# A decoder block on one Trainium2 core: values laid out with contiguous stationaries, keys placed earlier, three layer-norm statistics taken ahead

## The chip, the cores and the metric

One core of one Trainium2 chip runs the whole kernel. The time is the device time of one execution in microseconds (us); the time before is the median of three runs. The engines are named as the profile names them: PE (matmul, with its weight loads as a row of their own, PEld), ACT (scalar engine), DVE (vector engine), POOL (GpSimd) and SP, whose queue issues all the DMAs of this kernel.

## The reference

`x` holds 8 sequences of 256 tokens with 256 numbers each. Three residual layers follow one another, each on a layer norm of `x` without scale or shift:

```python
x = x + attn(norm(x), Wk, Wq, Wv)             # causal, one head of width 256, scores / 16
x = x + xattn(norm(x), ctx, ctx, mask, ...)   # 16 heads of width 16, 77 context rows per sequence
x = x + ffn(norm(x), ...)                     # gated shared MLP (512) + 8 routed experts (256), top 2
```

The cross attention is, for each sequence: `softmax(q k^T / 4) v` per head with `q = norm(x) Wq^T + bq`, `k = ctx Wk^T + bk`, `v = ctx Wv^T + bv`, followed by an output projection `Wo` with bias. All arithmetic is in 32-bit floating point.

## The kernel before

**Tiles.** The 2,048 tokens are 16 tiles of 128. Four tiles, that is two sequences, make a *pair*; there are four pairs (`PAIRS`), the last called `LAST`. To keep the precision of 32 bits, each matrix operand is split into a high and a low half (`hi` on ACT, `lo` on DVE or POOL), and `product` (L234) makes three matmuls for each term: high by low, low by high, high by high.

**Stages.** A setup transposes the weights and makes the keys and values of all eight sequences. Then comes the self attention of pair 0, and then a loop of three rounds (`Fori(0, PAIRS - 1)` on every engine), in which round *i* interleaves the cross attention of pair *i* with the self attention of pair *i* + 1. The cross attention of pair `LAST` follows outside the loop, and the feed-forward part runs over the four pairs. The order on every engine is written out by hand as a list of calls, and engines wait for each other by semaphores. Nothing reorders the list: an instruction that waits holds up all that stands behind it on its engine.

**Keys.** `kT` holds the keys, channels by context rows. For a matmul that treats eight heads at once, SP copies them into a block-diagonal buffer `kb`, blanked once by POOL (`blank_keys`, L343), with one DMA for each head: `load_keys(p, b)` (L277) issues eight for sequence `b` of pair `p`. `scores` (L1198) waits for them by `kb_loaded`, and for the low half of the queries, which POOL makes in `queries_lo` (L361).

**Values.** `v_dram` is a buffer in device memory. The split values are written to it in the setup, and `load_values(p, b)` (L286) reads them into the block-diagonal buffer `vb` (blanked by `blank_values`, L348), eight DMAs for each sequence. In `attend` (L1228) `vb` is the stationary operand of 30 matmuls for each sequence, 15 for each half of the output: 5 groups of 16 keys by 3 split terms, each 128 x 128 by 256 columns. The stationary is taken out of `vb` with its columns 4 elements apart:

```python
terms = [([vb[:, b, c, :, :, f, s].rearrange("p h d -> p (h d)") for s in range(2)],
          c_probT[:, f * EC + c, :]) for c in range(EC)]
```

SP's queue holds, after the loads of the inputs, the store of the values, the keys of pair 0, the values of pair 0, and in the loop the keys and the values of the next pair, first those of sequence 0 and then those of sequence 1.

**Layer norm.** `norm_stats(r, p)` (L736) makes mean and variance of four tiles on DVE (four `bn_stats`, four `bn_aggr`, one add), `rstd_of(r)` (L339) raises the variance to the power -1/2 on POOL, and `norm_apply(r, p)` (L749) on DVE makes `xn`, which PE transposes (`transpose_x`, L1140; `transpose_x1`, L1146). Each pair has one norm ahead of the self attention and one behind it (`norm_2_stats`, L796).

**The places that the prediction speaks of.** On PE, `attend(i, 0, ...)` is followed by `transpose_probs(i, 2, 0)`, which waits for both halves of the normalised probabilities of tile 2. POOL makes these in `normalise` (L365), and between the two halves its list holds `rstd_of(2 * i + 3)`:

```python
normalise(i, 2, 0)
rstd_of(2 * i + 3)
normalise(i, 2, 1)
```

`attend(i, 1, 0)` and `attend(i, 1, 1)` have `scores(i + 1, 1, 0)` between them, which waits for the exponentials (`exps`, L499, ACT) of the tile before. At the top of a round, DVE has `norm_stats(2 * i + 2, i + 1)`, then `probs_lo(i, 0, 0)`, then `norm_apply(2 * i + 2, i + 1)`. In the setup, DVE has `norm_apply(1, 0)` (the second norm of pair 0) after `norm_2_stats(0)`, and POOL has `rstd_of(1)`, `blank_keys`, `blank_values`, `queries_lo(0, 0)`, `queries_lo(0, 1)`.

Of the kernel before, what the change touches and what calls it, by code (L numbers as in the profile page):

```python
# [14 lines left out]
P = 128  # L15
# [10 lines left out]
def build(nc, x_in, ctx_in, mask_in, Wk, Wq, Wv, cWq, cbq, cWk, cbk, cWv, cbv, cWo, cbo,  # L26
# [23 lines left out]
    LN_ROUNDS = 2 * PAIRS  # L50

    with ExitStack() as ctx:
# [9 lines left out]
        class Split:  # L62
# [15 lines left out]
        neg_half = sb("neg_half", [P, TP])  # L78
# [49 lines left out]
        vr = sb("vr", [KEYS, B, HT, DK, DT, 2], F32R, raw)  # L128
# [6 lines left out]
        vb = sb("vb", [P, 2, EC, HT, DK, DT, 2], F32R, att)  # L135
# [43 lines left out]
        v_dram = nc.dram_tensor("v_dram", (B, KP, HT, DK, DT, 2), F32, kind="Internal").ap()  # L179
# [16 lines left out]
            sem(n) for n in ("ln_stats", "ln_mv", "ln_var", "ln_rstd", "xn_ready"))  # L196
        xt_done, xt_hi, xt_lo = sem("xt_done"), sem("xt_hi"), sem("xt_lo")
# [49 lines left out]
        def _(sp):  # L247
# [17 lines left out]
            for dst, w in ((s_raw1, sw1), (s_raw3, sw3), (s_raw2, sw2)):  # L265
# [4 lines left out]
            sp.dma_start(v_dram[:, KEYS:KP].rearrange("b k h d f s -> k b (h d f s)"),  # L270
                         rep(zeros[:, :], 1, [KP - KEYS, B, 2 * D])).then_inc(v_stored, 16)
# [51 lines left out]
        def _(pool):  # L323
# [15 lines left out]
            def rstd_of(r):  # L339
                pool.wait_ge(ln_var, r + 1)  # L340
                g.tensor_tensor(rstd[:, :], var_eps[:, :], neg_half[:, :], ALU.pow).then_inc(ln_rstd, 1)  # L341
# [43 lines left out]
            with pool.Fori(0, PAIRS - 1) as i:  # L385
                rstd_of(2 * i + 2)
# [3 lines left out]
                rstd_of(2 * i + 3)  # L390
# [1069 lines left out]
```

## Time and profile before

| | us |
|---|---|
| median of 3 runs | 583.67 |
| the three runs | 580.92, 583.67, 585.35 |
| the profiled execution | 584.4 |
| its span in the trace | 582.6 |
| PE busy, share of the span | 499.7 (86%) |
| DVE busy, share of the span | 310.8 (53%) |
| ACT busy, share of the span | 248.2 (43%) |
| POOL busy, share of the span | 183.8 (32%) |
| mean granted PE clock, of full speed | 0.94 |

The span is the time from the first to the last instruction of one execution; the profiled execution lies 1.8 us above it. Times in the trace count from the start of the span. The first self attention lies at about 26 to 46 us, the three rounds of the loop start near 80, 144 and 206 us, the cross attention of the last pair at 266 and the feed-forward part at about 318. A row of the trace gives the start, the duration, engine, line and operation; in square brackets stands how long the engine was idle before it and what ended that. PE's matmuls are pipelined, so that the distance between two starts, and not the duration, is what one costs in a row of them.

### The profile page before, as it was taken

The numbers are of one execution on the slowest core, as the hardware profiler recorded it, in microseconds if no ns is written. First come the engines' busy times: TensorE is split into PE (matmuls) and PEld (weight loads), VectorE is DVE, ScalarE is ACT, GpSimd is POOL, SyncE is SP. The second block draws the span as 40 slices with busy tenths as digits, with TensorE's granted clock in tenths as the row PEclk, the third lists the DMA queues.
The fourth block names the chain that finished last, engine by engine and source line by source line (L and its number), as shares of the span: only waits on it lengthen the run. The fifth ranks groups of instructions, "written<-read, shape, count | busy, mean of one in ns | idle before, by whom it ended". The sixth has DMA issues, their size and how long they took to land.

```text
span 582.6 us, 8597 instructions
## 1 busy us (share of the span) xinstructions
PE 499.7 (86%) x2926; PEld 437.9 (75%) x2926; DVE 310.8 (53%) x752; ACT 248.2 (43%) x559; POOL 183.8 (32%) x120
## 2 busy tenths in 40 slices
PE   3596468979887978796869899999999999999996
PEld 3484357868786968695748789878898789978896
DVE  0679266765677567756451549633354334633233
ACT  1273054455345435445432854424433633424431
POOL 1004521251213420351210344422543344422632
PEclk9798679989899989988778999999999999999999
DMA  7600310010001000004000300010000000010001
GB/s 229 220 1 1 104 29 13 0 24 8 15 0 21 3 21 0 15 7 136 21 0 29 117 2 1 1 36 2 1 1 20 16 0 0 0 38 0 1 2 36
DMA packets 25355, 17.01 MB, mean 29 GB/s; under 512 B 12801, under 2 KB 24177, under 8 KB 25329
## 3 DMA queue, kind: packets, MB, share of 16 engines
q1 hardware_dynamic: 25329, 16.68, 9.7%
q8 instruction: 15, 0.25, 0.2%
q14 instruction: 11, 0.09, 0.1%
HBM read 12.00 MB, written 3.41 MB: 26 GB/s over the span
## 4 chain that ended last, share of the span: by engine, by line
PE 44%; issue 24%; POOL 12%; DVE 7%; ACT 7%; SPq 3%; DMA 1%; POOLq 1%; DVEq 0%; ACTq 0%
POOL hT_lo L418 7%; PE psO L237 5%; PE psO L239 5%; PE psO L238 5%; ACT c_exp L505 4%; PE psS L238 4%; PE psS L237 4%; PE psS L239 4%; PE psE L1224 3%; POOL hT_lo L414 3%; POOL c_prob L370 2%; PE psM L237 2%; PE psS L1210 2%; PE psM L239 2%; PE psM L238 2%
## 5 line engine op out<-in xcount | busy, mean ns | idle before, releaser
L418 POOL TENSOR_TENSOR hT_lo<-act,hT_hi 128x1024 fp32r<-128x1024 f32 x32 | 77.7, 2434 | 90.3 <-ACT hT_hi L431 90.3
L370 POOL TENSOR_TENSOR c_prob<-c_exp,c_inv 128x616 f32<-128x616 f32 x32 | 43.1, 1369 | 134.6 <-DVE c_inv L823 80.3
L431 ACT ACTIVATE hT_hi<-act 128x1024 fp32r<-128x1024 f32 (+1 forms) x48 | 44.0, 917 | 66.6 <-PE psO L239 57.2
L1051 DVE SCALAR_TENSOR_TENSOR x<-psE,gate,x 128x256 f32<-128x256 f32 (+1 forms) x64 | 28.0, 479 | 70.7 <-PE psE L239 70.5
L505 ACT ACTIVATE c_exp<-psS,c_neg_max 128x77 f32<-128x77 f32 x256 | 57.6, 372 | 17.3 <-DVE c_neg_max L816 17.3
L1224 PE MATMUL psE<-ident,c_prob 128*128 128x128 f32 x160 | 30.9, 315 | 23.9 <-DVE c_probT_lo L670 17.1
L237 PE MATMUL psS<-xf_hi,e_w_lo 128*128 128x512 f32 (+1 forms) x128 | 50.5, 395 | 0.0
L238 PE MATMUL psS<-xf_lo,e_w_hi 128*128 128x512 f32 (+1 forms) x128 | 50.2, 392 | 0.0
L239 PE MATMUL psS<-xf_hi,e_w_hi 128*128 128x512 f32 (+1 forms) x128 | 49.8, 389 | 0.0
L670 DVE TENSOR_TENSOR c_probT_lo<-psE,c_probT_hi 128x512 fp32r<-128x512 f32 (+1 forms) x48 | 28.8, 599 | 32.9 <-ACT c_probT_hi L431 32.9
L431 ACT ACTIVATE c_probT_hi<-psE 128x512 fp32r<-128x512 f32 (+1 forms) x48 | 26.1, 543 | 42.0 <-PE psE L1224 42.0
L1224 PEld LDWEIGHTS psE<-ident,c_prob 128*128 128x128 f32 x160 | 20.9, 158 | 30.2 <-DVE c_probT_lo L670 29.3
L649 ACT ACTIVATE act<-psS 128x1024 f32<-128x1024 f32 x32 | 32.8, 1025 | 24.9 <-PE psS L239 23.1
L237 PE MATMUL psE<-e_w_hi,hT_lo 128*128 128x256 f32 x128 | 36.6, 286 | 4.5 <-POOL hT_lo L418 4.5
L341 POOL TENSOR_TENSOR rstd<-var_eps,neg_half 128x4 f32<-128x4 f32 x12 | 12.2, 1017 | 89.3 <-DVE var_eps L747 89.3
L1210 PE MATMUL psS<-mask_add,ident_b 128*128 128x308 bf16 x64 | 22.5, 352 | 18.0 <-ACT c_exp L505 10.3
L414 POOL TENSOR_TENSOR hT_lo<-act,hT_hi 128x512 fp32r<-128x512 f32 x16 | 21.1, 1316 | 49.2 <-ACT hT_hi L431 49.2
L239 PE MATMUL psE<-e_w_hi,hT_hi 128*128 128x256 f32 x128 | 35.8, 280 | 0.0
L238 PE MATMUL psE<-e_w_lo,hT_hi 128*128 128x256 f32 x128 | 35.8, 280 | 0.0
L239 PE MATMUL psO<-e_w_hi,hT_hi 128*128 128x256 f32 x128 | 35.8, 280 | 0.0
L237 PE MATMUL psO<-e_w_hi,hT_lo 128*128 128x256 f32 x128 | 35.8, 280 | 0.0
L238 PE MATMUL psO<-e_w_lo,hT_hi 128*128 128x256 f32 x128 | 35.8, 280 | 0.0
(213 smaller groups left out, 1462.0 us busy)
## 6 DMA issues: line engine op xcount, KB each, us to landing
e_raw<-in_L_ffn_ew SPq DMA_DIRECT2D x16, 256.0 KB, 5.1
out_x<-x SPq DMA_DIRECT2D x4, 512.0 KB, 2.9
x<-in_x SPq DMA_DIRECT2D x1, 1536.0 KB, 9.1
s_raw<-in_L_ffn_sw SPq DMA_DIRECT2D x3, 512.0 KB, 9.6
vb<-v_dram SPq DMA_DIRECT2D x64, 20.0 KB, 2.0
v_dram<-vr SPq DMA_DIRECT2D x1, 1232.0 KB
kb<-kT SPq DMA_DIRECT2D x64, 19.2 KB, 1.9
ctx_raw<-in_ctx SPq DMA_DIRECT2D x1, 616.0 KB
```

The costliest lines, as they stand in the source:

```text
L237: nc.tensor.matmul(out, ll, rh, start=start and n == 0, stop=False)
L238: nc.tensor.matmul(out, lh, rl, start=False, stop=False)
L239: last = nc.tensor.matmul(out, lh, rh, start=False, stop=stop and n == len(terms) - 1)
L370: g.tensor_tensor(c_prob[:, f, 0:KEYS, :].rearrange("p k h -> p h k"), c_exp[:, f, :, :], rep(c_inv[:, f, :], 2, [P, HT, KEYS]), ALU.mult) ...
L414: g.tensor_tensor(hT.lo[:, u, :], act32[:, u % 2, 1, :], f32(hT.hi[:, u, :]), ALU.subtract).then_inc(sh_lo, 1)
L418: g.tensor_tensor(hT.lo[:, at, :], act32[:, e % 2, :, :], f32(hT.hi[:, at, :]), ALU.subtract).then_inc(ex_lo, 1)
L431: return a.activation(out, in_, ACT.Copy, scale=scale)
L505: last = a.activation(c_exp[:, f, h, :], psS[:, 2 * f + h // HB, (h % HB) * KEYS:(h % HB) * KEYS + KEYS], ACT.Exp, bias=c_neg_max[:, f, h: ...
L649: a.activation(act32[:, e % 2, :, :], psS[:, 2 * (e % 2):2 * (e % 2) + 2, :], ACT.Gelu).then_inc(ex_act, 1)
L670: return d.tensor_tensor(out, in0, in1, ALU.subtract)
L1210: t_.matmul(out.rearrange("p (h k) -> p h k", k=KEYS), ident_b[:, :], rep(mask_add[:, t % 2, :], 1, [P, HB, KEYS]), start=True, stop=False)
L1224: last = t_.transpose(psE[:, (g - 4 * n) * P:(g - 4 * n + 1) * P], c_prob[:, f, c * KROWS:(c + 1) * KROWS, :].rearrange("p k h -> p (k h)" ...
```

## The change

1. **Values.** `vr`, `v_dram` and `vb` get the layout (high or low, then 256 channels in a row), so that a stationary of `attend` is 128 elements side by side. The keys' rows are stored by group: `v_dram` is (sequence, row in the group, group, half, channel). One DMA of `load_values` was 16 partitions of 5 runs of 64 elements (256 bytes), and is now 16 partitions of 20 runs of 16 elements (64 bytes): 320 runs where there were 80, the same 20 KB. The store of the values is five DMAs (`v_stored` counts six with the blank rows) and not one.
2. **Keys.** SP waits for three of four parts of `kT` and loads the keys of pair 0 before it stores the values. DVE makes the third part earlier. POOL blanks `kb` before it waits for the second norm.
3. **Splits.** The three `shared_weight_lo` go from DVE to POOL. The splits of the values are one instruction for two sequences instead of two.
4. **Statistics.** The first norms of pairs 1 to 3 get their statistics in the setup: `norm_stats_ahead` on DVE (12 `bn_stats`, 12 `bn_aggr`, one add) after the queries of pair 0, and `rstd_ahead` on POOL (one power over 12 columns). In the loop `norm_stats` and the first `rstd_of` go, and `norm_apply_ahead` stands at the top of the round, ahead of `probs_lo(i, 0, 0)`.

The diff, cut to its core:

```diff
-        vr = sb("vr", [KEYS, B, HT, DK, DT, 2], F32R, raw)
+        vr = sb("vr", [KEYS, B, 2, D], F32R, raw)
-        vb = sb("vb", [P, 2, EC, HT, DK, DT, 2], F32R, att)
+        vb = sb("vb", [P, 2, EC, 2, D], F32R, att)
-        v_dram = nc.dram_tensor("v_dram", (B, KP, HT, DK, DT, 2), F32, kind="Internal").ap()
+        v_dram = nc.dram_tensor("v_dram", (B, KROWS, EC, 2, D), F32, kind="Internal").ap()
+        V_STORES = EC + 1
...
-            sp.wait_ge(v_hi_c, B // 2)
-            sp.wait_ge(v_lo_c, B // 2)
-            sp.dma_start(v_dram[:, 0:KEYS].rearrange("b k h d f s -> k b (h d f s)"),
-                         f32(vr[:, :, :, :, :, :]).rearrange("k b h d f s -> k b (h d f s)")).then_inc(v_stored, 16)
...
-                    sp.dma_start(f32(vb[h:P:HT, b, :, h, :, :, :]).rearrange("p c d f s -> p c (d f s)"),
-                                 v_dram[2 * p + b].rearrange("(c k) h d f s -> k c h (d f s)", k=KROWS)[:, :, h, :]
+                    sp.dma_start(f32(vb[h:P:HT, b]).rearrange("p c s (f h d) -> p (c s f) h d", f=DT, d=DK)[:, :, h, :],
+                                 v_dram[2 * p + b].rearrange("k c s (f h d) -> k (c s f) h d", f=DT, d=DK)[:, :, h, :]
                                  ).then_inc(vb_loaded[b], 16)
             sp.wait_ge(blank, 1)
-            sp.wait_ge(k_lo, 4)
+            sp.wait_ge(k_lo, 3)
             load_keys(0, 0)
             load_keys(0, 1)
+            sp.wait_ge(v_hi_c, B // 2)
+            sp.wait_ge(v_lo_c, B // 2)
+            for c in range(EC):
+                k0, k1 = c * KROWS, min((c + 1) * KROWS, KEYS)
+                sp.dma_start(v_dram[:, 0:k1 - k0, c].rearrange("b k s d -> k b (s d)"),
+                             f32(vr[k0:k1]).rearrange("k b s d -> k b (s d)")).then_inc(v_stored, 16)
...
+            def rstd_ahead():
+                pool.wait_ge(ln1_var, 1)
+                g.tensor_tensor(rstd1[:, :], var_eps1[:, :], neg_half[:, :], ALU.pow).then_inc(ln1_rstd, 1)
...
             rstd_of(0)
+            blank_keys()
+            shared_weight_lo(0)
+            shared_weight_lo(1)
+            shared_weight_lo(2)
             rstd_of(1)
-            blank_keys()
             blank_values()
+            rstd_ahead()
             queries_lo(0, 0)
...
             with pool.Fori(0, PAIRS - 1) as i:
-                rstd_of(2 * i + 2)
                 normalise(i, 1, 0)
...
+            def norm_apply_ahead(p):
+                dve.wait_ge(ln1_rstd, 1)
+                for t in range(TP):
+                    at = TP * (p - 1) + t
+                    last = d.tensor_scalar(xn[:, t, :], x[:, TP * p + t, :], mv1[:, bass.ds(at, 1), 0],
+                                           rstd1[:, bass.ds(at, 1)], ALU.subtract, ALU.mult)
+                last.then_inc(xn_ready, 1)
...
             queries(0, 1)
+            dve.wait_ge(ld_x, 16)
+            norm_stats_ahead()
             shift(0, 0, 0)
...
             with dve.Fori(0, PAIRS - 1) as i:
-                norm_stats(2 * i + 2, i + 1)
+                norm_apply_ahead(i + 1)
                 probs_lo(i, 0, 0)
-                norm_apply(2 * i + 2, i + 1)
...
-                terms = [([vb[:, b, c, :, :, f, s].rearrange("p h d -> p (h d)") for s in range(2)], c_probT[:, f * EC + c, :]) for c in range(EC)]
+                terms = [([vb[:, b, c, s, f * P:f * P + P] for s in range(2)], c_probT[:, f * EC + c, :]) for c in range(EC)]
```

On POOL, in the setup, this stands before (`zeros` and the masks are past; `qT_lo` is the low half of the queries of pair 0, two instructions; `x<-x,bo_rep` is the output bias):

```order
L341 TENSOR_TENSOR rstd<-var_eps,neg_half 128x4 [waits ln_var,consts]
L341 TENSOR_TENSOR rstd<-var_eps,neg_half 128x4 [waits ln_var]
L346 MEMSET kb 128x4928 [waits ctxT_done,w_lo]
L351 MEMSET vb 128x5120 [waits v_biased,k_lo]
L363 TENSOR_TENSOR qT_lo<-q,qT_hi 128x512 [waits q_hi] x2
L359 TENSOR_TENSOR x<-x,bo_rep 128x1024 [waits ld_small,xn_ready]
```

and this stands there now:

```order
L350 TENSOR_TENSOR rstd<-var_eps,neg_half 128x4 [waits ln_var,consts]
L364 MEMSET kb 128x4928 [waits ctxT_done,w_lo]
L359 TENSOR_TENSOR s_w_lo<-s_raw,s_w_hi 128x1024 [waits sw_hi] x3
L350 TENSOR_TENSOR rstd<-var_eps,neg_half 128x4 [waits ln_var]
L369 MEMSET vb 128x5120 [waits v_biased,k_lo]
L354 TENSOR_TENSOR rstd<-var_eps,neg_half 128x12 [waits ln1_var]
L381 TENSOR_TENSOR qT_lo<-q,qT_hi 128x512 [waits q_hi] x2
L377 TENSOR_TENSOR x<-x,bo_rep 128x1024 [waits ld_small,xn_ready]
```

The blanking of `kb` and the three splits have moved ahead of the second `rstd`, and the power over 12 columns now stands between the blanking of `vb` and the two `qT_lo`.

On SP, from the last load of an input to the first loads of the values, this stands before (`kb<-kT` and `vb<-v_dram` are one DMA for each head, 16 for the two sequences):

```order
L266 DMA s_raw<-in_L_ffn_sw 128x4x256
L270 DMA v_dram<-zeros 3x8x512 [waits setup_pool]
L274 DMA v_dram<-vr 77x8x512 [waits v_lo_c,v_hi_c]
L282 DMA kb<-kT 16x4x77 [waits k_lo,blank]
L282 DMA kb<-kT 16x4x77 x15
L290 DMA vb<-v_dram 16x5x64 [waits v_stored,blank]
L290 DMA vb<-v_dram 16x5x64 x15
```

and this now:

```order
L273 DMA s_raw<-in_L_ffn_sw 128x4x256
L277 DMA v_dram<-zeros 3x8x512 [waits setup_pool]
L284 DMA kb<-kT 16x4x77 [waits k_lo,blank]
L284 DMA kb<-kT 16x4x77 x15
L303 DMA v_dram<-vr 16x8x512 [waits v_lo_c,v_hi_c]
L303 DMA v_dram<-vr 16x8x512 x3
L303 DMA v_dram<-vr 13x8x512
L292 DMA vb<-v_dram 16x20x16 [waits v_stored,blank]
L292 DMA vb<-v_dram 16x20x16 x15
```

The 16 DMAs of the keys have moved ahead of the store of the values, the store is five DMAs, and a DMA of the values has 20 runs of 16 elements in place of 5 of 64.

On DVE, at the top of a round, this stands before (rows named ISA compute addresses; `stats`, `mv` and `var_eps` are the statistics, `c_probT_lo` is `probs_lo(i, 0, 0)`):

```order
L739 BN_STATS stats<-x 128x6
L741 ISA
L734 MEMSET wait_carrier 128x1 [waits ln_stats]
L744 BN_AGGR mv<-stats 128x2 x4
L747 TENSOR_SCALAR var_eps<-mv 128x4 [waits ln_mv]
L827 ISA
L670 TENSOR_TENSOR c_probT_lo<-psE,c_probT_hi 128x4x128 [waits et_hi]
L752 TENSOR_SCALAR xn<-x,mv,rstd 128x256 [waits ln_rstd]
L752 TENSOR_SCALAR xn<-x,mv,rstd 128x256 x3
```

and this now:

```order
L774 ISA [waits ln1_rstd]
L774 ISA
L774 TENSOR_SCALAR xn<-x,mv1,rstd1 128x256
L774 ISA x2
L774 TENSOR_SCALAR xn<-x,mv1,rstd1 128x256
L774 ISA x2
L774 TENSOR_SCALAR xn<-x,mv1,rstd1 128x256
L774 ISA x2
L774 TENSOR_SCALAR xn<-x,mv1,rstd1 128x256
L856 ISA
L688 TENSOR_TENSOR c_probT_lo<-psE,c_probT_hi 128x4x128 [waits et_hi]
```

The statistics are gone from ahead of `c_probT_lo`, and the four instructions that make `xn`, which stood behind it, are ahead of it, each with two address instructions. PE's list of calls is the same in both.

## Rows read from the trace of the kernel before

**Rows 1.** Instructions on the tile vb: ns min/median/max, first and last start.

```profile
L238 PEld LDWEIGHTS psO<-c_probT_lo,vb x80: 329/329/341, 108.4 to 312.2; 128*128 128x128 f32 x80
```

**Rows 2.** Instructions on the tile kb, a weight load of contiguous columns.

```profile
L238 PEld LDWEIGHTS psS<-kb,qT_hi x64: 187/190/337, 71.0 to 283.4; 128*128 128x128 f32 x64
```

**Rows 3.** Chain that ended last, first round: start, us on the chain, what.

```profile
94.95 0.12 PE psM L239
...
108.21 0.51 PE psO L237
108.72 0.23 PE psO L238
...
115.49 0.44 PE psE L1224 x4
...
127.06 0.21 PE psO L237
```

**Rows 4.** Timeline of POOL during the first attend of round 0.

```profile
111.99 1.01 POOL L341 TENSOR_TENSOR rstd<-var_eps,neg_half 128x4 f32<-128x4 f32 x1 [3.99 <-DVE var_eps L747]
112.97 1.38 POOL L370 TENSOR_TENSOR c_prob<-c_exp,c_inv 128x616 f32<-128x616 f32 x1
```

**Rows 5.** Timeline of ACT around the second attend of round 0.

```profile
132.74 3.57 ACT L505 ACTIVATE c_exp<-psS,c_neg_max 128x77 f32<-128x77 f32 x16 [1.28 <-DVE c_neg_max L816]
140.42 0.60 ACT L431 ACTIVATE oT_hi<-psO 128x512 fp32r<-128x512 f32 x1 [4.11 <-PE psO L239]
```

**Rows 6.** Timeline of DVE at the top of round 1.

```profile
144.24 1.39 DVE L739 BATCH_NORM_STATS2 stats<-x 128x6 f32 x4
...
146.20 0.69 DVE L670 TENSOR_TENSOR c_probT_lo<-psE,c_probT_hi 128x512 fp32r<-128x512 f32 x1
147.39 1.38 DVE L752 TENSOR_SCALAR xn<-x,mv,rstd 128x256 f32 x4 [0.50 <-POOL rstd L341]
```

**Rows 7.** Timeline of ACT at the top of round 1.

```profile
145.08 0.60 ACT L431 ACTIVATE c_probT_hi<-psE 128x512 fp32r<-128x512 f32 x1 [0.61 <-PE psE L1224]
```

**Rows 8.** Timeline of ACT during the first attend of pair LAST.

```profile
285.03 3.57 ACT L505 ACTIVATE c_exp<-psS,c_neg_max 128x77 f32<-128x77 f32 x16 [2.02 <-DVE c_neg_max L816]
291.62 0.60 ACT L431 ACTIVATE c_probT_hi<-psE 128x512 fp32r<-128x512 f32 x1 [3.02 <-PE psE L1224]
```

**Rows 9.** Timeline of PE: first matmul of the last attend.

```profile
305.69 0.51 PE L237 MATMUL psO<-c_probT_hi,vb 128*128 128x256 f32 x1 [0.93 <-DVE c_probT_lo L670]
```

**Rows 10.** Timeline of PE: the first scores of pair 0.

```profile
70.80 0.42 PE L1210 MATMUL psS<-mask_add,ident_b 128*128 128x308 bf16 x1 [7.73 <-DMA kb<-kT]
```

**Rows 11.** Timeline of DVE in the setup.

```profile
49.92 4.76 DVE L752 TENSOR_SCALAR xn<-x,mv,rstd 128x256 f32<-128x256 f32 x4
...
63.11 0.75 DVE L807 SCALAR_TENSOR_TENSOR q<-psM,bq_col,q_scale 128x512 f32<-128x512 f32 x1 [0.79 <-PE psM L239]
```

**Rows 12.** Timeline of POOL in the setup.

```profile
48.41 1.01 POOL L341 TENSOR_TENSOR rstd<-var_eps,neg_half 128x4 f32<-128x4 f32 x1 [25.29 <-DVE var_eps L747]
49.37 4.21 POOL L346 MEMSET kb<- 128x4928 f32 x1
...
64.60 1.26 POOL L363 TENSOR_TENSOR qT_lo<-q,qT_hi 128x512 fp32r<-128x512 f32 x1 [0.27 <-ACT qT_hi L431]
65.82 2.34 POOL L359 TENSOR_TENSOR x<-x,bo_rep 128x1024 f32<-128x1024 f32 x1
```

**Rows 13.** Timeline of SP's queue in round 0.

```profile
115.66 5.82 SPq L290 DMA_DIRECT2D vb<-v_dram  x8
121.73 6.54 SPq L282 DMA_DIRECT2D kb<-kT  x8
```

**Rows 14.** Windows of all engines: busy us (count) of each, granted clock, DMA.

```profile
126.60:130.00 3.40, 3.40 (x17) 3.08 (x15) 1.53 (x3) 1.35 (x3) 2.66 (x3) 0.50 0.10 17
147.10:150.50 3.40, 3.40 (x16) 3.13 (x16) 1.98 (x5) 0.60 (x1) 0.25 (x1) 0.50 0.12 23
```

**Rows 15.** Timeline of PE ahead of the first of these stretches.

```profile
125.55 0.54 PE L1224 MATMUL psE<-ident,c_prob 128*128 128x128 f32 x3 [2.10 <-POOL c_prob L370]
```

More of the change, by code:

```diff
@@ L50, in build @@
     LN_ROUNDS = 2 * PAIRS
+    OWN_STATS = 1 + PAIRS
     with ExitStack() as ctx:
@@ L77, in build @@
         rstd = sb("rstd", [P, TP])
-        neg_half = sb("neg_half", [P, TP])
+        neg_half = sb("neg_half", [P, NT - TP])
+        stats1 = sb("stats1", [P, NT - TP, 6])
+        mv1 = sb("mv1", [P, NT - TP, 2])
+        var_eps1 = sb("var_eps1", [P, NT - TP])
+        rstd1 = sb("rstd1", [P, NT - TP])
         wait_carrier = sb("wait_carrier", [P, 1])
@@ L196, in build @@
             sem(n) for n in ("ln_stats", "ln_mv", "ln_var", "ln_rstd", "xn_ready"))
+        ln1_stats, ln1_mv, ln1_var, ln1_rstd = (sem(n) for n in ("ln1_stats", "ln1_mv", "ln1_var", "ln1_rstd"))
         xt_done, xt_hi, xt_lo = sem("xt_done"), sem("xt_hi"), sem("xt_lo")
@@ L340, in rstd_of, with shared_weight_lo @@
                 pool.wait_ge(ln_var, r + 1)
-                g.tensor_tensor(rstd[:, :], var_eps[:, :], neg_half[:, :], ALU.pow).then_inc(ln_rstd, 1)
+                g.tensor_tensor(rstd[:, :], var_eps[:, :], neg_half[:, 0:TP], ALU.pow).then_inc(ln_rstd, 1)
+            def rstd_ahead():
+                pool.wait_ge(ln1_var, 1)
+                g.tensor_tensor(rstd1[:, :], var_eps1[:, :], neg_half[:, :], ALU.pow).then_inc(ln1_rstd, 1)
+            def shared_weight_lo(n):
+                w, raw_w = ((s_w1, s_raw1), (s_w3, s_raw3), (s_w2, s_raw2))[n]
+                pool.wait_ge(sw_hi, n + 1)
+                g.tensor_tensor(w.lo[:, :, :], raw_w[:, :, :], f32(w.hi[:, :, :]), ALU.subtract).then_inc(sw_lo, 1)
             def blank_keys():
@@ L401, in _ @@
             normalise(LAST, 2, 0)
-            rstd_of(LN_ROUNDS)
+            rstd_of(OWN_STATS)
             normalise(LAST, 2, 1)
@@ L461, in context_values_hi @@
                 act.wait_ge(v_biased, j + 1)
-                for b in (2 * j, 2 * j + 1):
-                    last = copy(vr[:, b, :, :, :, 0].rearrange("k h d f -> k f h d"),
-                                v32[:, b, :].rearrange("k (f h d) -> k f h d", f=DT, d=DK))
-                last.then_inc(v_hi_c, 1)
+                copy(vr[:, 2 * j:2 * j + 2, 0, :], v32[:, 2 * j:2 * j + 2, :]).then_inc(v_hi_c, 1)
             def shared_weight_hi(n):
@@ L720, in context_values_lo @@
                 dve.wait_ge(v_hi_c, j + 1)
-                for b in (2 * j, 2 * j + 1):
-                    last = sub(vr[:, b, :, :, :, 1].rearrange("k h d f -> k f h d"),
-                               v32[:, b, :].rearrange("k (f h d) -> k f h d", f=DT, d=DK),
-                               f32(vr[:, b, :, :, :, 0]).rearrange("k h d f -> k f h d"))
-                last.then_inc(v_lo_c, 1)
-            def shared_weight_lo(n):
-                w, raw_w = ((s_w1, s_raw1), (s_w3, s_raw3), (s_w2, s_raw2))[n]
-                dve.wait_ge(sw_hi, n + 1)
-                sub(w.lo[:, :, :], raw_w[:, :, :], f32(w.hi[:, :, :])).then_inc(sw_lo, 1)
+                two = slice(2 * j, 2 * j + 2)
+                sub(vr[:, two, 1, :], v32[:, two, :], f32(vr[:, two, 0, :])).then_inc(v_lo_c, 1)
             def carry():
@@ L747, in norm_stats, with norm_stats_ahead @@
                 d.tensor_scalar(var_eps[:, :], mv[:, :, 1], EPS, None, ALU.add).then_inc(ln_var, 1)
+            def norm_stats_ahead():
+                for t in range(NT - TP):
+                    last = d.bn_stats(stats1[:, t, :], x[:, TP + t, :])
+                last.then_inc(ln1_stats, 1)
+                dve.wait_ge(ln1_stats, 1)
+                for t in range(NT - TP):
+                    last = d.bn_aggr(mv1[:, t, :], stats1[:, t, :])
+                last.then_inc(ln1_mv, 1)
+                dve.wait_ge(ln1_mv, 1)
+                d.tensor_scalar(var_eps1[:, :], mv1[:, :, 1], EPS, None, ALU.add).then_inc(ln1_var, 1)
+            def norm_apply_ahead(p):
[5 more added lines that the diff above has]
+                last.then_inc(xn_ready, 1)
             def norm_apply(r, p):
@@ L855, in _ @@
             context_keys_lo(1)
+            context_keys_lo(2)
             mixed_lo(0, 0)
```

32 lines of the change are left out of this document (14 added, 18 removed).

## The prediction

> **What bounds the kernel now.** I began with the busy shares in the table above: PE has 86%, DVE, the next, 53%, so a stage can gain where PE's own work gets shorter, as far as the next engine lets it. The list of instructions by tile then shows one kind of weight load unlike the others: those out of `vb` take 329 ns [rows 1], those of other 128 x 128 operands about 190 [rows 2]. The chain that ended last gives what this costs in a row of matmuls of 256 columns: 0.23 us from one to the next out of `vb`, 0.12 out of contiguous stationaries [rows 3]. All 30 matmuls of the first attend lie on that chain, from 108.21 to 115.49. Last I read the engines' timelines around the attends, at the top of a round and in the setup, to see what is late once PE is not.
>
> **Attend, the first of a round.** I take the step of four elements for the cause of the 329 ns, since only these loads have it, and give the new stationaries the step of 0.12. That is 0.11 x 30 = 3.4 us less for each sequence. The ends of this price are 0 and 3.4; I take 3.4, as the contiguous loads of this size show it. Of this, however, the first attend of a round keeps only 1.0. It would end at 112.1, and PE's next instruction needs the second half of `normalise(i, 2, ...)`. On POOL this stands behind `rstd`, which starts at 111.99 when DVE's second statistics are there; the half runs from 112.97 to 114.35 [rows 4]. None of that depends on the attend. So PE goes on at about 114.5 in place of 115.5, and a wait that the slow weight loads had hidden comes into the open. Three rounds: -3.0.
>
> **Attend, the second of a round.** ACT takes its result at 140.42 after an idle time of 4.11 [rows 5]. Counted back from there stand 15 matmuls (3.5), scores (eight matmuls of 308 columns at 0.14, by the 0.12 of 256: 1.1) and 15 matmuls (3.5), so it begins near 132.2. The scores in the middle wait for the first eight exponentials, which end at 132.74 + 3.57 / 2 = 134.5 [rows 5]. Now the first half ends at 134.0, PE waits 0.5, does the scores to 135.7 and the second half (1.8) to 137.5. With 0.1 for the hand-over ACT gets the result 2.8 earlier, within its idle time. Projection, addition and the next scores follow it. Three rounds: -8.4.
>
> **Statistics at the top of a round.** Before, DVE spent 144.24 to 146.20 on them ahead of `probs_lo` [rows 6]. Its other input, ACT's high half, was ready at 145.08 + 0.60 [rows 7], so only 0.5 is on the path. Now the 1.38 of `xn` [rows 6] stands there, with eight address instructions, and ends about when the high half is there. The sum is between a gain of 0.5 and a loss of 0.3 if those cost 0.1 each. I take a gain of 0.3, as the address instructions between the four old statistics show no cost. It counts in the two rounds that begin behind another; the last pair has no such statistics. Together: -0.6.
>
> **The last pair.** Its first attend could be 3.4 shorter, but ACT is busy with exponentials until 288.60, and now takes PE's next result at 291.62 [rows 8]: -3.0. The second starts at 305.69 [rows 9] with nothing but PE behind it: -3.4. Together: -6.4.
>
> **The setup.** The keys no longer wait behind the values, so PE's wait of 7.73 for them [rows 10] goes. So does most of the 4.76 of the second `xn` [rows 11], which runs while POOL blanks `kb` [rows 12]: elsewhere it takes 1.38 [rows 6], hence 3.4 less, and the queries of pair 0 are there at 63.86 - 3.4 = 60.5 [rows 11]. But what is late next is on POOL. `qT_lo` now stands behind `rstd_ahead`, which waits for `norm_stats_ahead`, which DVE starts only after the queries. By one set of four, 1.96 [rows 6], twelve tiles take at most 5.9; I take 5.5, as the gaps come once. POOL's power takes 1.01 for 4 columns [rows 12]; if that were all fixed, 12 cost 1.0, if all by column, 3.0. A plain operation over 512 columns takes 1.26 [rows 12], so little of the 1.01 is fixed: I take 2.6. Then come two `qT_lo`, 1.26 each. The first scores start at 60.5 + 5.5 + 2.6 + 2.5 = 71.1, where they started at 70.80 [rows 10]. The gain of the setup is spent in POOL's queue: +0.3, between -1.3 and +0.7.
>
> **At nothing.** Three splits on POOL at 2.34 each [rows 12], 7.0, and the blanking of `kb`, 4.21, fall into its idle time of 25.29 ahead of the second `rstd` [rows 12]; uncovered they would cost 11.2. The five stores have until the loop starts at 80, the first values until the first attend at 108.21. In the loop SP's eight DMAs of values take 5.82, and then the keys of the other sequence 6.54 [rows 13]; the next round needs those at about 140.7, three behind the end of its second attend, so there is room unless the short runs cost several times as much (below).
>
> **Sum.** -3.0 - 8.4 - 0.6 - 6.4 + 0.3 = -18.1 against the profiled execution of 584.4, which is 0.7 above the median of 583.67 and within the three runs. Taken off the median this gives 565.6; I say 566.0.
>
> **Rivals.**
>
> *The clock takes more.* Two stretches of a round stand at a granted clock of 0.50 [rows 14], the lower of the two levels (1.2 and 2.4 GHz); PE waits 2.10 right ahead of the first [rows 15]. The new wait, 112.1 to 114.5, is as long. Behind it stand 4 transposes (0.44 [rows 3]), scores (1.1) and 12 more transposes (1.3), 2.9 us; at half clock a matmul of 256 columns steps by 0.21 in place of 0.12 [rows 3], so this costs up to 2.0, three times. At half clock a contiguous attend gains only 0.02 a step on the 0.23: if those of the last pair fall there, 5.0 of their 6.4 go. Against it: the attends just ahead are denser in matmuls than they were. 565.6 + 6.0 + 5.0 = 576.6. Chance 0.13.
>
> *The clock gives some back.* If the two stretches at 0.50, 3.4 us each [rows 14], ran at full clock, because PE's waits fall otherwise, they would shrink to about 1.9: 1.5 x 2 x 3 = 9.0. That gives 556.6. Chance 0.12.
>
> *Slower: the 64-byte runs.* The mechanism is SP's queue. The keys of the second sequence stand behind eight DMAs of values, now 0.73 each (5.82 / 8) [rows 13]. With d for each they land about 112.1 + 8 d + 6.5 + 2, the 2 a guess for the last one's way, against a need at 140.7; it decides from d = 2.5. At four times as long, as there are four times the runs, d = 2.9 and a round loses 3.2: 575. At five times a round loses 9: 592, slower than before. For it: the runs are 320 in place of 80. Against it: the keys' DMAs have 64 runs and take 0.82 (6.54 / 8) [rows 13], more than those with 80, so the time doesn't go by their number. The Trainium skill (DMA: Bandwidth & Descriptors, the table at its top) sets 512 bytes as the least transfer for the full rate; both layouts miss it, the new one by more, and this rival is what that would do here. Chance of any loss 0.07, of a slower kernel 0.04.
>
> *The change doesn't do what it says.* If the 329 ns come from something other than the step, the attends stay as they are, and the setup and the statistics leave 583.4. Only a comparison of unlike matmuls speaks against it. In the Trainium skill (TensorE: Matmul & The Clock Gate, LDWEIGHTS) a load's time is its number of columns over 1.2, in ns, 107 for 128 columns; by that rule the layout changes nothing and the time is this rival's. The rows disagree: loads of 128 columns stand at 329 and at 190 ns. Chance 0.06.
>
> **How the numbers follow.** The forecast has 0.62; with 1.3 and 0.7 either way in the setup and a few half-clock stretches more or fewer at 1.5 to 2 each, its own range is 560 to 572. The first two rivals widen this to 556 and 577; what is left out is the two last rivals, the outer half of the others, and little more. A measurement of this kernel tells about 1%, 5.8 us, from no change, so faster is below 577.8. Faster: 0.62, and 0.09 of the first rival, 0.12, 0.04 of the third, together 0.87. Same: 0.04 of the first, 0.05 of the last, 0.09. Slower: 0.04.
>
> **What would show it.** Weight loads out of `vb` near 190 ns and 0.12 between their matmuls; after the first attend of a round a wait of PE for POOL's `c_prob` of 2 us or more; the wait for `kb` gone and one for `qT_lo` in its place, with the power over 12 columns between 1.0 and 3.0; rounds some 4 us shorter; eight DMAs of values still near 6 us. The prediction is wrong if the loads stay at 329, if PE waits for `kb` inside the loop, or if the granted clock stands at 0.50 for longer than before.

## The result and the profile after

Measured on the same chip, the changed kernel takes 560.91 us (median of 4 runs, 560.15 to 561.93), the kernel before 583.52 (4 runs). The ratio is 0.9617, 95% interval 0.9576 to 0.9658. The forecast was 566.0, its range 556 to 577. The profiled execution took 561.93 us with a span of 560.1, so 22.5 less than the span of before, where the prediction's sum was 18.1.

The instructions on the tile `vb` (ns min/median/max, first and last start) answer [rows 1]:

```profile
L245 PEld LDWEIGHTS psO<-c_probT_lo,vb x80: 187/188/330, 106.4 to 288.4; 128*128 128x128 f32 x80
...
L245 PE MATMUL psO<-c_probT_lo,vb x80: 278/279/415, 106.5 to 288.6; 128*128 128x256 f32 x80
```

The median load fell from 329 to 188 ns; what is left at 330 lies in stretches at half clock. The timeline of POOL during the first attend of round 0 answers [rows 4]:

```profile
110.03 1.02 POOL L350 TENSOR_TENSOR rstd<-var_eps,neg_half 128x4 f32<-128x4 f32 x1 [3.97 <-DVE var_eps L757]
111.02 1.30 POOL L388 TENSOR_TENSOR c_prob<-c_exp,c_inv 128x616 f32<-128x616 f32 x1
```

and the timeline of PE at its end, and in the middle of the second attend:

```profile
109.65 0.28 PE L245 MATMUL psO<-c_probT_lo,vb 128*128 128x256 f32 x1
109.77 0.28 PE L246 MATMUL psO<-c_probT_hi,vb 128*128 128x256 f32 x1
112.38 0.66 PE L1250 MATMUL psE<-ident,c_prob 128*128 128x128 f32 x4 [2.33 <-POOL c_prob L388]
...
131.21 0.31 PE L1236 MATMUL psS<-mask_add,ident_b 128*128 128x308 bf16 x1 [0.62 <-ACT c_exp L523]
```

The matmuls of the attend start 0.12 apart, where [rows 3] had 0.23. PE is through with them near 110.0 and stands still until POOL's second half is done: the wait that the slow loads had covered. In the second attend it stands for the exponentials, 0.62 where 0.5 was forecast.

ACT takes each attend's result as `oT_hi`, at once when PE has it, so the starts of these eight rows cut the run into stages. The timeline of ACT, these rows alone, two for each pair; the second row answers [rows 5]:

```profile
110.08 0.60 ACT L452 ACTIVATE oT_hi<-psO 128x512 fp32r<-128x512 f32 x1 [4.35 <-PE psO L246]
134.32 0.60 ACT L452 ACTIVATE oT_hi<-psO 128x512 fp32r<-128x512 f32 x1 [1.44 <-PE psO L246]
165.30 0.60 ACT L452 ACTIVATE oT_hi<-psO 128x512 fp32r<-128x512 f32 x1 [4.36 <-PE psO L246]
189.49 0.60 ACT L452 ACTIVATE oT_hi<-psO 128x512 fp32r<-128x512 f32 x1 [1.44 <-PE psO L246]
220.46 0.60 ACT L452 ACTIVATE oT_hi<-psO 128x512 fp32r<-128x512 f32 x1 [4.36 <-PE psO L246]
247.05 0.60 ACT L452 ACTIVATE oT_hi<-psO 128x512 fp32r<-128x512 f32 x1 [1.44 <-PE psO L246]
272.75 0.59 ACT L452 ACTIVATE oT_hi<-psO 128x512 fp32r<-128x512 f32 x1
288.99 0.60 ACT L452 ACTIVATE oT_hi<-psO 128x512 fp32r<-128x512 f32 x1 [4.35 <-PE psO L246]
```

The same eight rows of the kernel before start at 115.53, 140.42, 176.94, 201.81, 238.32, 263.16, 292.11 and 313.05. With the first scores (70.80 before, 68.94 now) and the spans, that makes the ledger below; the forecast's terms are divided at the same points (a first attend ends 3.4 earlier, and PE then waits all but 1.0 of that away).

| stage | before | after | moved | forecast |
|---|---|---|---|---|
| start to the first scores | 70.80 | 68.94 | -1.9 | +0.3 |
| to the end of the first attend | 44.73 | 41.14 | -3.6 | -3.4 |
| first to second attend, rounds 0 and 1 | 24.89, 24.87 | 24.24, 24.19 | -1.3 | -0.8 |
| the same, round 2 | 24.84 | 26.59 | +1.8 | -0.4 |
| second attend to the next round's first, two | 36.52, 36.51 | 30.98, 30.97 | -11.1 | -7.4 |
| second attend of round 2 to the end | 319.44 | 313.05 | -6.4 | -6.4 |

At the top of round 1 the timelines of DVE and of ACT answer [rows 6, 7]:

```profile
138.34 1.38 DVE L774 TENSOR_SCALAR xn<-x,mv,rstd 128x256 f32 x4
139.64 0.68 DVE L688 TENSOR_TENSOR c_probT_lo<-psE,c_probT_hi 128x512 fp32r<-128x512 f32 x1
```

```profile
138.99 0.60 ACT L452 ACTIVATE c_probT_hi<-psE 128x512 fp32r<-128x512 f32 x1 [0.62 <-PE psE L1250]
```

The low half starts 0.05 after the high half is done: the statistics are off its path, and the address instructions around `xn` show no cost.

The windows of all engines (length, then busy us and count of PE, PEld, DVE, ACT, POOL, then the granted clock, DMA share, GB/s) answer [rows 14]:

```profile
118.30:121.70 3.40, 3.40 (x9) 2.63 (x8) 2.56 (x5) 2.04 (x10) 1.81 (x2) 0.50 0.17 29
139.20:142.60 3.40, 2.22 (x18) 2.12 (x19) 1.81 (x4) 0.98 (x2) 0.00 (x0) 1.00 0.24 25
```

The stretch at half clock behind the first attend has a successor in round 0, the one at the top of the round has none: the same work stands at full clock. From the first attend's start to the last one's end the granted clock is 0.50 for 37 us in the trace of before, and for 20 in this one.

The setup, on PE, DVE and POOL, answers [rows 10 to 12]:

```profile
68.94 0.44 PE L1236 MATMUL psS<-mask_add,ident_b 128*128 128x308 bf16 x1 [10.71 <-POOL qT_lo L381]
```

```profile
50.38 1.39 DVE L781 TENSOR_SCALAR xn<-x,mv,rstd 128x256 f32<-128x256 f32 x4
...
55.07 1.28 DVE L688 TENSOR_TENSOR vr<-v,vr 77x512 fp32r<-77x512 f32 x2
...
58.27 0.75 DVE L836 SCALAR_TENSOR_TENSOR q<-psM,bq_col,q_scale 128x512 f32<-128x512 f32 x1 [0.63 <-PE psM L246]
58.94 4.01 DVE L761 BATCH_NORM_STATS2 stats<-x 128x6 f32<-128x256 f32 x12
62.98 0.91 DVE L765 BATCH_NORM_AGGREGATE mv<-stats 128x2 f32<-128x6 f32 x12
```

```profile
64.17 2.27 POOL L354 TENSOR_TENSOR rstd<-var_eps,neg_half 128x12 f32<-128x12 f32 x1 [6.33 <-DVE var_eps L768]
66.41 2.48 POOL L381 TENSOR_TENSOR qT_lo<-q,qT_hi 128x512 fp32r<-128x512 f32 x2
```

PE's wait for the keys is gone, and a longer one for `qT_lo` is in its place. SP's timeline in round 0 answers [rows 13]; eight DMAs of 64-byte runs take 5.72 where they took 5.82:

```profile
110.23 5.72 SPq L292 DMA_DIRECT2D vb<-v_dram  x8
116.20 5.89 SPq L284 DMA_DIRECT2D kb<-kT  x8
```

### The profile page after: what moved, and what is told of

It reads as the page before. It is cut to its first block, busy times and chain, and to the rows that moved or that the text cites. A ratio compares the mean times of both kernels' runs of the same rounds, so it can differ in the third digit from the quotient of the medians.

```text
span 560.1 us, 8594 instructions
## 1 busy us (share of the span) xinstructions
PE 469.4 (84%) x2926; PEld 406.1 (73%) x2926; DVE 301.7 (54%) x740; ACT 246.8 (44%) x555; POOL 190.2 (34%) x121
## 4 chain that ended last, share of the span: by engine, by line
PE 35%; issue 30%; POOL 17%; DVE 7%; ACT 7%; SPq 2%; DMA 1%; POOLq 1%; DVEq 0%; ACTq 0%
POOL hT_lo L439 7%; ACT c_exp L523 4%; POOL c_prob L388 4%; PE psS L244 3%; PE psS L245 3%; PE psS L246 3%; POOL hT_lo L435 3%; PE psE L1250 3%; PE psO L244 2%; PE psO L246 2%; PE psO L245 2%; PE psM L244 2%; PE psM L245 2%; PE psM L246 2%; PE psE L244 2%
## 5 line engine op out<-in xcount | busy, mean ns | idle before, releaser
L1250 PE MATMUL psE<-ident,c_prob 128*128 128x128 f32 x160 | 29.5, 303 | 29.8 <-DVE c_probT_lo L688 16.6
L1250 PEld LDWEIGHTS psE<-ident,c_prob 128*128 128x128 f32 x160 | 19.7, 152 | 37.1 <-DVE c_probT_lo L688 27.9
L1236 PE MATMUL psS<-mask_add,ident_b 128*128 128x308 bf16 x64 | 21.0, 327 | 24.0 <-POOL qT_lo L381 12.1
L1077 DVE SCALAR_TENSOR_TENSOR x<-psO,gate,x 128x256 f32<-128x256 f32 (+1 forms) x64 | 28.0, 479 | 14.0 <-PE psO L246 13.9
```

The lines of the kernel that those rows point to most:

```text
L1077: last = d.scalar_tensor_tensor(x[:, TP * c + t, :], psY[n][:, (t % 2) * D:(t % 2 + 1) * D], gate[:, t, e:e + 1], x[:, TP * c + t, :], ALU ...
L1250: last = t_.transpose(psE[:, (g - 4 * n) * P:(g - 4 * n + 1) * P], c_prob[:, f, c * KROWS:(c + 1) * KROWS, :].rearrange("p k h -> p (k h)" ...
```

## The experiments

Each ratio below is to the kernel before, run on the same chip.

**The layout alone.** The kernel before, with the new `vr`, `vb` and `v_dram`, their stores, loads and stationaries; keys, statistics and POOL's order stay:

```diff
...
-        vb = sb("vb", [P, 2, EC, HT, DK, DT, 2], F32R, att)
+        vb = sb("vb", [P, 2, EC, 2, D], F32R, att)
...
```

> The kernel before with the contiguous values alone (store, loads, stationaries); keys, statistics and POOL's order as before. By the terms of the prediction: 3 x 1.0 for the first attends, 3 x 2.8 for the second ones, 6.4 in the last pair, so 583.5 - 17.8 = 565.7 us, with weight loads out of vb near 188 ns. If the stretches at half clock that fell away in the loop come with the layout too, it is 561 to 563. If instead they come with the statistics ahead, the time stays near 566 and the number of stretches in the loop as before. If the step is not the cause: 583.

567.55 us (4 runs), ratio 0.9766 (0.9721 to 0.9811), loads at 188 ns. The stage from the first attend's end to the last one's takes 179.2 in this trace and 178.9 in the changed kernel's (197.5 before): there the layout brings nearly all of it by itself, though the changed kernel would stand lower without the 2.4 that its round 2 loses at half clock. But the setup becomes longer, which I had not expected. On PE:

```profile
73.69 0.42 PE L1207 MATMUL psS<-mask_add,ident_b 128*128 128x308 bf16 x1 [9.99 <-DMA kb<-kT]
```

The five stores stand ahead of the keys on SP (60.05 to 65.71), and the first scores start 2.9 later than before, of which 0.7 is a later start already (the transposes of `xn` ahead of them, 55.43 against 54.74). ACT's rows of three attends separate the terms of the stage from a second attend to the next first:

```profile
139.81 0.60 ACT L434 ACTIVATE oT_hi<-psO 128x512 fp32r<-128x512 f32 x1 [1.44 <-PE psO L240]
171.57 0.60 ACT L434 ACTIVATE oT_hi<-psO 128x512 fp32r<-128x512 f32 x1 [4.35 <-PE psO L240]
195.75 0.60 ACT L434 ACTIVATE oT_hi<-psO 128x512 fp32r<-128x512 f32 x1 [1.44 <-PE psO L240]
228.63 0.60 ACT L434 ACTIVATE oT_hi<-psO 128x512 fp32r<-128x512 f32 x1 [4.35 <-PE psO L240]
```

It takes 31.76 in round 1 and 32.88 in round 2, and what differs is one stretch, in the windows:

```profile
143.00:146.40 3.40, 1.50 (x13) 1.18 (x12) 3.18 (x12) 1.46 (x5) 0.67 (x1) 1.00 0.30 28
202.80:206.20 3.40, 3.40 (x17) 3.19 (x15) 1.91 (x5) 0.85 (x2) 0.00 (x0) 0.50 0.12 24
```

So the 5.54 that this stage lost are 3.64 of the layout (36.52 to 32.88, both with a stretch at 0.50), 1.12 of the clock (to 31.76), and 0.78 of the statistics (to 30.98). PE's rows behind the scores at the top of round 1 show where the statistics count a second time, here and then in the changed kernel:

```profile
147.82 0.30 PE L240 MATMUL psS<-kb,qT_hi 128*128 128x308 f32 x1
148.22 1.09 PE L1140 MATMUL psM<-ident,xn 128*128 128x128 f32 x8
```

```profile
141.85 0.30 PE L246 MATMUL psS<-kb,qT_hi 128*128 128x308 f32 x1
142.00 1.03 PE L1169 MATMUL psM<-ident,xn 128*128 128x128 f32 x8
```

Here DVE has `xn` at 148.16, so that the transposes of `xn` start 0.40 after the last score; in the changed kernel `xn` has long been there, and they start 0.15 after it.

**The layout undone.** The changed kernel with the old layout.

```diff
...
-        vb = sb("vb", [P, 2, EC, 2, D], F32R, att)
+        vb = sb("vb", [P, 2, EC, HT, DK, DT, 2], F32R, att)
...
```

> The changed kernel with the old layout of the values alone. By the measured terms the setup keeps its 1.9 and the statistics 0.6: 581 us, with weight loads near 329 ns and PE's wait for POOL's c_prob behind the first attend hidden again. If the statistics ahead bring full clock to the loop by themselves, 576 to 578.

578.23 us (10 runs), ratio 0.9945 (0.9924 to 0.9966), nearer to the second expectation: without the layout the rest of the change is worth half a per cent. The loads are at 329 ns. From the first `oT_hi` to the last it takes 191.9 in place of 197.5, with the clock at 0.50 for 17 us in place of 37, though of the loop's work only the statistics differ. The layout alone also has 17 us there, and both together 20: the half-clock stretches fall away with either part, and not twice. In the setup it is the other way: alone and undone start the first scores 2.9 and 0.2 later than before, both together 1.9 earlier. The first scores here:

```profile
71.04 0.44 PE L1240 MATMUL psS<-mask_add,ident_b 128*128 128x308 bf16 x1 [10.71 <-POOL qT_lo L379]
```

The changed kernel gains the 2.1 from 71.04 to 68.94 in two places. The query matmuls, from 55.72 to DVE's taking them at 60.36, stand at half clock here for the most part, and take 4.64; in the changed kernel they are at full clock, 55.20 to 58.27, 3.07. The other 0.5 is that they start earlier: `vr` is written by four contiguous splits of 512 columns, 0.68 each on DVE, in place of eight strided ones of 256 at 0.63.

**POOL's power behind the queries.**

```diff
-            rstd_ahead()
             queries_lo(0, 0)
             queries_lo(0, 1)
+            rstd_ahead()
```

> The changed kernel with POOL's power over 12 columns behind the two splits of the queries in place of ahead of them. If POOL's queue sets the end of the setup, the splits run from about 59 to 61.5, the first scores start near 61.6 in place of 68.9, DVE takes them once its statistics end at 64, and 5.5 to 7 us go: 554 to 555.5 us. Rival: keys or PE's half clock end that stretch; then at most 2 go, 559 or more.

553.37 us (4 runs), ratio 0.9524 (0.9489 to 0.9558). The first scores:

```profile
61.97 0.44 PE L1236 MATMUL psS<-mask_add,ident_b 128*128 128x308 bf16 x1 [2.85 <-POOL qT_lo L381]
```

Seven microseconds earlier; the queue of POOL did set the end of the setup, as the prediction's fifth term has it.

**The statistics undone.** The first statistics of pairs 1 to 3 back at the top of their rounds, and their powers on POOL with them.

```diff
...
-            norm_stats_ahead()
...
-                norm_apply_ahead(i + 1)
+                norm_stats(2 * i + 2, i + 1)
                 probs_lo(i, 0, 0)
+                norm_apply(2 * i + 2, i + 1)
...
```

> The changed kernel with the statistics of the first normalisation of pairs 1 to 3 back at the top of their rounds (no power over 12 columns). If they are what stands in the setup's way: the first scores near 61.6, 7 us less, against 0.6 to 1 more in the two rounds: 554 to 555 us. If they are what keeps the loop at full clock, rounds go from 55.2 back to 57 or more, and the time is 558 or more.

555.52 us (4 runs), ratio 0.9557 (0.9515 to 0.96): a part of the change costs 3.5 (by the ratios) to 5.4 us (by the medians) where it stands. The stage from a second attend to the next first takes 31.73 and 32.86, as with the layout alone, so the 0.75 to 0.78 a round of the statistics show again. From the first attend's start to the last one's end the clock is at 0.50 for 17 us here, not longer than in the changed kernel: with the new layout it is not the early statistics that keep the clock up.

**The halves together, and both orders.**

```diff
                 normalise(i, 2, 0)
-                rstd_of(i + 2)
                 normalise(i, 2, 1)
+                rstd_of(i + 2)
```

> The changed kernel with POOL's second half of the normalisation ahead of rstd in the loop, so that it no longer stands behind DVE's second statistics. If that order is what holds the first attends' gain at 1.0, PE's wait of 2.3 for c_prob goes, and xn, which ran beside POOL's half, takes 1.4 in place of 2.35: 1.0 to 2.3 a round, 3 to 7 in all, 554 to 558 us. If something else is late there (ACT's or DVE's copies of the transposes), less than 1 in all: 560 or more.

> The changed kernel with both orders of POOL: the power over 12 columns behind the queries' splits, and the second half of the normalisation ahead of rstd. The first alone gave 7.5. If the two gains add up: 546.5 to 550.5 us. If the half-clock stretches come back where PE's waits go, less than half of the second is left: 551 or more.

557.32 us (6 runs), 0.9542 (0.9514 to 0.9571), and with the power behind as well 548.55 us (6 runs), 0.9418 (0.9383 to 0.9452). POOL's timeline of the first of the two:

```profile
106.45 1.49 POOL L388 TENSOR_TENSOR c_prob<-c_exp,c_inv 128x616 f32<-128x616 f32 x1 [1.16 <-DVE c_inv L852]
109.27 1.02 POOL L350 TENSOR_TENSOR rstd<-var_eps,neg_half 128x4 f32<-128x4 f32 x1 [1.33 <-DVE var_eps L757]
```

PE goes from the attend to the transposes without a wait (109.13): the order of POOL's list made this wait. But most of its 2.33 comes back behind it, on PE:

```profile
111.76 1.10 PE L1169 MATMUL psM<-ident,xn 128*128 128x128 f32 x8 [0.88 <-DVE xn L781]
...
120.45 0.65 PE L1250 MATMUL psE<-ident,c_prob 128*128 128x128 f32 x4 [2.13 <-POOL c_prob L388]
```

PE now waits 0.88 for `xn`, which DVE can make only after POOL's `rstd`, and later 2.13 for `c_prob`, where the changed kernel waits 0.58. From the first attend's end to the second's it takes 23.67, 23.68 and 23.73 in the three rounds, against 24.24, 24.19 and 26.59, so the order itself is worth 0.5 a round, less than was expected; the larger part is 2.4 in round 2, where two stretches at half clock have become one. Within the intervals both gains add up, and this last kernel is the fastest of the study.

**A step of two.** High and low next to each other.

```diff
...
-        vb = sb("vb", [P, 2, EC, 2, D], F32R, att)
+        vb = sb("vb", [P, 2, EC, D, 2], F32R, att)
...
```

> The changed kernel with high and low halves of the values next to each other, so that the weight loads out of vb read with a step of two elements (before four, now one), and the runs in the DMAs are 128 bytes. If the time of a load goes with the step: about (187 + 329) / 2 = 235 to 260 ns, 0.15 to 0.18 between matmuls, and 566 to 571 us. If a step is free up to some size: 187 ns and 561. If any step costs the whole: 329 ns and 578.

561.24 us (4 runs), ratio 0.9608 (0.9572 to 0.9644). The loads:

```profile
L245 PEld LDWEIGHTS psO<-c_probT_lo,vb x80: 194/198/330, 107.0 to 289.1; 128*128 128x128 f32 x80
```

198 ns: half the step of four costs 10 ns of the 141. The price is not in proportion to the step, and contiguity is not needed. The Trainium skill (SBUF — State Buffer, Door 1: The DMA port swizzle) describes lines of 16 bytes, of which at least two accesses have to hit the same one for full rate; a step of two fp32 has two hits a line, a step of four has one, and the loads agree with that rule. It also calls a step of four fp32 free, and there 329 ns disagree; the measurement decides.

**More DMAs.** The same bytes and runs of the values in the loop, each DMA in two or five parts.

```diff
+        SPLIT = 5
...
+                    for part in parts:
+                        sp.dma_start(f32(vb[h:P:HT, b]).rearrange("p c s (f h d) -> p (c s f) h d", f=DT, d=DK)[:, part, h, :],
...
```

> The changed kernel with each DMA of values in the loop in two parts, 16 a sequence, which is 1.45 us for what was one DMA. The prediction's bound says that SP's queue decides from 2.5: no loss, 560 to 562 us, and no wait of PE for kb in the loop. If the queue has less room than that bound says, PE waits for kb and it is 565 or more.

> The changed kernel with each DMA of values in the loop in five parts, 40 a sequence in place of 8, the same bytes and runs. If SP's time goes by the number of its DMAs, 40 take 5 x 5.7 = 28.6; two such and two loads of keys are 69 a round, more than its 55.2, so PE waits for kb and vb and the kernel goes to 590 to 600 us. That is the point from which the rival of the prediction decides, passed by a wide margin. If the time goes by the number of runs or bytes, SP's 5.7 stays and the time is 561.

With 16 it is 559.96 us (6 runs), 0.9594 (0.9562 to 0.9626): no loss. With 40 it is 608.8 us (4 runs), 1.0423 (1.0378 to 1.0468), slower than before. SP and PE's waits in the latter:

```profile
110.76 30.66 SPq L296 DMA_DIRECT2D vb<-v_dram  x40
142.01 5.90 SPq L285 DMA_DIRECT2D kb<-kT  x8
```

```profile
PE psS L1240 <- DMA kb<-kT: 44.3, 3, 19.0
```

The rival with SP's queue is a real mechanism: 1.5 us for each head's values (11.72 / 8) does no harm, 3.8 (30.66 / 8) costs 48 us. The bound of 2.5 lies between. SP's time goes by the number of DMAs, not by their runs: 8, 16 and 40 of them with the same runs and bytes take 5.72, 11.72 and 30.66. I had expected 590 to 600; SP needs 73 a round, not 69, and from 40 us to the end of the last attend PE's clock is at 0.50 for 85 us in place of 41.

**The keys behind the stores**, in the changed kernel, and in the one with the power behind.

```diff
-            sp.wait_ge(blank, 1)
-            sp.wait_ge(k_lo, 3)
-            load_keys(0, 0)
-            load_keys(0, 1)
             sp.wait_ge(v_hi_c, B // 2)
             sp.wait_ge(v_lo_c, B // 2)
...
+            sp.wait_ge(blank, 1)
+            sp.wait_ge(k_lo, 3)
+            load_keys(0, 0)
+            load_keys(0, 1)
```

> The changed kernel with the loads of the keys' diagonal blocks back behind the five stores of the values. If the early keys carry part of the setup's gain, the blocks now land when the stores (56.4 to 63.2) and the first eight or sixteen loads (5.5 to 11) are through, at 71 to 74, PE's wait in front of the first scores ends on kb again, and 2 to 5 us are lost: 563 to 566 us. If POOL's queue hides the keys anyway: 561.

> The changed kernel with both POOL's power behind the queries' splits and the loads of the keys' blocks behind the stores of the values. Alone the first gave 7.5 and the second cost nothing, since the first blocks landed just before qT_lo was there. If the early keys are hidden only by POOL's queue, the blocks at about 68.5 now hold the first scores, which power behind alone starts at 62: nearly all of its gain goes, 558 to 561 us, and PE waits for kb. If the early keys are worth nothing in any case: 553.4.

561.52 us (4 runs), 0.9637 (0.9599 to 0.9675): nothing lost, and the loss that I had expected was wrong. The first sequence's eight loads leave SP from 60.60 on, take half of the 12.04 that sixteen take, and land 1.9 later, at 68.5; `qT_lo` releases the first scores at 68.99. With the power behind, the same move costs what that had gained: 559.14 us (4 runs), 0.9621 (0.9566 to 0.9676).

```profile
68.98 0.41 PE L1236 MATMUL psS<-mask_add,ident_b 128*128 128x308 bf16 x1 [9.86 <-DMA kb<-kT]
```

The early keys are worth nothing in the change as it stands and 5.8 us once POOL's queue is out of the way.

**The last pair's halves together too.**

```diff
             normalise(LAST, 2, 0)
-            rstd_of(OWN_STATS)
             normalise(LAST, 2, 1)
+            rstd_of(OWN_STATS)
```

> The kernel with both orders of POOL, and the second half of the normalisation ahead of rstd in the last pair too. One more wait of PE for c_prob of 2.3 goes, as the loop's three did at 1.2 each: 547 to 547.5 us, against 548.5. If ACT's exponentials hold the last pair's first attend, nothing: 548.5.

552.15 us (6 runs, 548.09 to 554.1), ratio 0.9453 (0.9417 to 0.9488): no gain; the interval overlaps that of both orders. There was no wait to save. In both traces POOL has the second half done before the last pair's first attend ends (at 255.28 and 259.70), and PE goes on to the transposes at once (257.73 and 262.88). Its first wait behind the attend is for `c_probT_lo`, 1.41 and 1.42. That is not ACT's exponentials either: they end at 257.62 in the first of the two, and ACT is then idle for 0.74 until PE's transposes come. This pair of kernels also shows how far two executions differ with the clock: they are one program up to about 250 us, yet from the first scores to the first `oT_hi` the profiled execution of this one takes 42.83, the other 39.31, and the granted clock there is 0.50 for over 13 us and over 6 us.

## Why the prediction came out as it did

- *The cause.* The step of four does it; 0.12 a matmul, as taken from [rows 3]. The layout alone, the layout undone and the step of two show it from three sides. By the rule cited in the prediction (the Trainium skill, TensorE: Matmul & The Clock Gate, LDWEIGHTS: columns over 1.2) each would take 107 ns, and the runs disagree: loads of the same 128 columns took 188, 198 and 329 ns.
- *First attend of a round.* -1.0 forecast. From the attend's start to the next transposes it is 7.11 before and 6.13 after, -0.98, and the new wait for POOL is 2.33. The halves together show that POOL's order makes this wait, and that `xn` and the next `c_prob` stand close behind it: with the wait gone a round gains 0.5 more and not 2.33.
- *Second attend.* Its wait in the middle and ACT's idle time ([rows 5], 4.11 to 1.44) came as worked out; first to second attend moved by 0.65 where the divided terms have 0.4.
- *Statistics.* Mis-sized: 0.75 to 0.78 a round, not 0.3. The end of the range was a gain of 0.5, from the input that came second, and PE's wait for `c_probT_lo` there fell by that, from 1.90 (the layout alone) to 1.42. The step left out a second path: the old order made `xn` late too, and PE's transposes of it now start 0.25 sooner after the scores.
- *Last pair.* -6.4 in sum. From the second attend of round 2 to the last `oT_hi` it is 49.89 before, 48.55 with the layout undone and 41.94 now. The last two have the clock at 0.50 equally long there (10 us, before 20), so the layout gives 6.6 and the clock 1.3; behind it 1.6 are lost again, where a stretch at 0.50 from 299 to 303 us stands that the trace of before does not have. ACT, which was to be the limit of the first attend, came near it: its idle time of 3.02 ([rows 8]) is 0.70 now.
- *Setup.* The step that failed: +0.3 forecast, -1.9 measured, outside its range of -1.3 to +0.7. The path was as described: PE waits for `qT_lo`, behind the power and the statistics. By the terms of the sum, the queries are there at 59.0 in place of 60.5, the twelve statistics take 5.15 in place of 5.5, the power 2.27 in place of 2.6, and the two `qT_lo` 2.48 as taken. The largest miss is the queries: left out was what the contiguous `vr` saves in the splits (0.5 against the layout undone), and the query matmuls at full clock (1.6), which the sum had at half clock, as before. That the layout undone has the first scores at 71.04, beside a forecast of 71.1, is chance: its queries are 0.6 late by the sum, and the next two terms 0.7 short.
- *The clock.* The rival that gives some back came true in part. Two stages from a second attend to the next first lost a stretch at 0.50, worth 1.12 each by the two rounds of the layout alone; round 2's first to second attend has two such stretches, where rounds 0 and 1 have one and none, and takes 2.4 more than they do. The time of one and the same kernel goes with the clock, too: of the 42 runs of the kernel before beside the experiments, the 11 with a mean granted clock up to 0.943 average 583.9 us, the 9 from 0.953 on 580.8. The sum of the other rival was slightly low by its own terms: 2.84 us at 0.21 in place of 0.12 cost 2.1 and not 2.0, and two attends that keep 0.6 each lose 5.2 and not 5.0 of the 6.4, which makes about 577 in place of 576.6.
- *At nothing.* The three splits on POOL end at 42.5, well ahead of the second `rstd` at 49.33; no run moves them alone. The five stores cost nothing, as the keys stand ahead of them and `qT_lo` is later still: with the keys behind them the changed kernel takes the same time. Where the keys set the first scores, in the layout alone, these start 2.9 later, 0.7 of it from a later start.
- *The 64-byte runs.* The rival did not come: SP's eight DMAs take 5.72, in place of 5.82, and land in 2.2 us in place of 2.0. The Trainium skill (DMA: Bandwidth & Descriptors, the table at its top) sets 512 bytes as the least transfer for the full rate. From runs of 256 bytes to runs of 64, at 20 KB for each DMA, the loss here is these 0.2. The chances count this rival with 0.08 for its 0.07 and the last one with 0.05 for its 0.06, which changes no verdict.
- *What stays open.* Why a given stretch is granted half clock and its counterpart in the next round is not: the runs show where it happened, and no kernel here was made to change that alone.

The surplus over the forecast, 4.4 by the ledger, is then 2.2 in the setup (0.7 of it in the statistics and the power, the rest in the queries), 1.0 of the statistics in the loop, 1.0 of the layout (0.5 in the first two stages to a second attend, 2 x 0.24 in the two behind them), and 0.2 to the end of the first attend, which no run divides further. In the loop the clock gives 2.2 in two rounds and takes 2.2 in round 2; that these cancel is luck, as nothing in the prediction says so.

## What to carry to other kernels

Compare one weight load with another of the same size before blaming the matmuls: 329 against 190 ns was the whole diagnosis, and a step of 8 bytes would have done as well as contiguity. When a bottleneck is shortened, read what stands in front of the next consumer on its own queue: both orders on POOL, one line each, were worth half as much again as the change had gained (12 on top of 22.6, the larger part of it from the power). Read on behind that wait, too: of the 2.33 that the second of these orders removed, 0.5 a round stayed gone, as the next consumers were late in their turn. An edit that measures as nothing can be covered by another one, as the early keys were; try it again when the cover is gone.

## What was unexpected in the hardware

- The step of four costs DVE too: with one operand and the result at that step, 77 x 256 took 634 ns; contiguous, 77 x 512 took 678, and at a step of two 680. The old pattern also has one level more, which no run separates from its step.
- POOL's power takes 1.02 us for 4 columns and 2.27 for 12, so by these two sizes, an estimate, about 0.4 fixed and 0.16 a column.
